# Even heads of the second attention: eight small exponents against one of 512 columns, with scaling and subtraction on other engines

## What was changed

For the even heads (`h == 0`) of blocks 1, 2 and 3 of each chunk, VectorE first multiplies the 512 score columns by `1/rms` into a tile in SBUF (`scaled`) and takes the maxima from there; GpSimd subtracts the maxima from the 512 columns in place; ScalarE makes one exponent of 512 columns without bias or scale, written with a stride to the even heads' places. Odd heads, and block 0's even heads, are as before. That is 24 of the 64 groups of eight exponents.

```diff
--- before.py
+++ after.py
@@ -514,6 +514,16 @@
 
             return ap.rearrange("p (q h) -> p q h", h=2)[:, :, h]
 
+        scaled = rope_s[:, 0].rearrange("p (q s) -> p q s", s=SEQ)
+
+        def together(j, h):
+
+            return h == 0 and j > 0
+
+        def over_keys(ap):
+
+            return ap.unsqueeze(2).to_broadcast([P, PAIRS, SEQ])
+
         def lag(b, j, back):
 
             return divmod(b * CHUNK_BLOCKS + j - back, CHUNK_BLOCKS)
@@ -824,6 +834,10 @@
                 if j == 0:
                     pool.wait_ge(q_rms_out, c + 1)
                 pool.wait_ge(att2_m_ready, (c * CHUNK_BLOCKS + j) * 2 + h + 1)
+                if together(j, h):
+                    pool.tensor_tensor(scaled, scaled, over_keys(heads_of(p_max[:, j % 2], h)),
+                                       ALU.subtract).then_inc(att2_b_ready, 1)
+                    return
                 pool.tensor_tensor(heads_of(p_neg[:, j % 2], h), heads_of(p_max[:, j % 2], h),
                                    heads_of(q_neg2[c % 2][:, j * HEADS:(j + 1) * HEADS], h),
                                    ALU.mult).then_inc(att2_b_ready, 1)
@@ -1833,6 +1847,10 @@
             def softmax_exp(c, j, h):
 
                 act.wait_ge(att2_b_ready, (c * CHUNK_BLOCKS + j) * 2 + h + 1)
+                if together(j, h):
+                    go(p_sc[:, j % 2].rearrange("p (q h s) -> p q h s", h=2, s=SEQ)[:, :, h], scaled,
+                       ACT.Exp).then_inc(att2_e_ready, 1)
+                    return
                 for p in range(PAIRS):
                     at = 2 * p + h
                     ins = go(p_sc[:, j % 2, at * SEQ:(at + 1) * SEQ], score_heads[h][:, p * SEQ:(p + 1) * SEQ],
@@ -2378,6 +2396,14 @@
             def scores_max(c, j, h):
 
                 dve.wait_ge(att2_s_done, (c * CHUNK_BLOCKS + j) * 2 + h + 1)
+                if together(j, h):
+                    dve.wait_ge(q_rms_out, c + 1)
+                    order(tt(scaled, score_heads[h][:].rearrange("p (q s) -> p q s", s=SEQ),
+                             over_keys(heads_of(q_rms2[c % 2][:, j * HEADS:(j + 1) * HEADS], h)), ALU.mult))
+                    order.wait()
+                    vec.tensor_reduce(heads_of(p_max[:, j % 2], h), scaled, AX_X,
+                                      ALU.max).then_inc(att2_m_ready, 1)
+                    return
                 vec.tensor_reduce(heads_of(p_max[:, j % 2], h), score_heads[h][:].rearrange(
                     "p (q s) -> p q s", s=SEQ), AX_X, ALU.max).then_inc(att2_m_ready, 1)
```

## The computation

```python
q = _rmsnorm(_rope(q), q_norm_w)
k = _rmsnorm(_rope(k), k_norm_w)
scores = jnp.einsum('bqgtd,bqgsd->bqgts', q, k) * scale
scores = jnp.where(mask[None, None, None], scores, NEG)
attn = jax.nn.softmax(scores, axis=-1)
out = jnp.einsum('bqgts,bqgsd->bqgtd', attn, v)
```

## Baseline

| | |
|---|---|
| time, median of 3 runs (lowest, highest) | 2179.22 us (2178.65, 2185.0) |
| the profiled execution's own time, its span | 2178.89 us, 2177.1 us |
| busy over the span: PE, PEld, DVE, ACT, POOL | 2085.6, 1605.9, 1481.7, 1253.4, 480.4 us |
| exponents of the second attention (L1838), both heads, all blocks | 512 of about 0.45 us, 160.2 us |
| maximum of 8 heads (L2381), 512 columns | 0.69 us |
| bias of 8 heads (L827), 8 columns | 0.21 us |
| one of ScalarE's copies or squares of 512 columns | 0.60 to 0.75 us |
| PE idle from 1780 to 1960 us, before the first score matmul (L1284) | 4.0 us in 5 waits, longest 0.8 |
| PE idle there before the transposes of the weights (L1328) | 2.0 us in 5 waits, longest 0.4 |

### Profiler output for the unedited kernel

How to read it: one execution, slowest core, us unless ns; L and a number is a source line. 1 busy time by engine, 2 the same in 40 slices (tenths; PEclk the granted TensorE clock), 3 DMA queues, 4 the chain that set the end, 5 groups by cost and what they waited for, 6 DMA issues and landing times.

```text
span 2177.1 us, 49864 instructions
## 1 busy us (share of the span) xinstructions
PE 2085.6 (96%) x19120; PEld 1605.9 (74%) x19120; DVE 1481.7 (68%) x2508; ACT 1253.4 (58%) x2722; POOL 480.4 (22%) x812
## 2 busy tenths in 40 slices
PE   6999999999999999999999999999889889999798
PEld 4777777777777777777777777877555567878675
DVE  4766666667666666766666666677566668888476
ACT  2555555555555555555555555454466559999865
POOL 4100000000010010001001001100567745565543
PEclk9999999999999999999999999999999979999899
DMA  3000000000000000000000000000000000000000
GB/s 106 4 2 3 2 3 3 2 4 2 4 2 3 3 2 4 2 3 2 4 2 4 4 2 4 2 1 1 1 1 2 2 2 4 4 4 4 3 10 14
DMA packets 58225, 12.44 MB, mean 6 GB/s; under 512 B 55183, under 2 KB 56911, under 8 KB 57807
## 3 DMA queue, kind: packets, MB, share of 16 engines
q1 hardware_dynamic: 58063, 10.15, 2.7%
HBM read 9.09 MB, written 1.05 MB: 5 GB/s over the span
## 4 chain that ended last, share of the span: by engine, by line
PE 79%; issue 8%; POOL 5%; ACT 5%; DVE 3%; SPq 0%; DMA 0%; POOLq 0%; DVEq 0%; ACTq 0%
PE bank L984 22%; PE bank L977 15%; PE bank L979 15%; PE bank L969 7%; PE bank L961 2%; PE bank L1289 2%; PE bank L1374 2%; POOL p_sc L747 1%; PE bank L1341 1%; PE bank L1375 1%; PE bank L1388 1%; PE bank L1169 1%; PE bank L1300 1%; PE bank L1328 1%; PE bank L1498 1%
## 5 line engine op out<-in xcount | busy, mean ns | idle before, releaser
L2062 DVE SCALAR_TENSOR_TENSOR prod_bd<-bank,neg_b,abar 128x450 f32<-128x450 f32 x684 | 468.5, 685 | 441.8 <-PE bank L984 429.8
L1572 ACT ACTIVATE ah_sb<-bank 128x450 f32<-128x450 f32 x684 | 373.8, 546 | 632.3 <-PE bank L979 632.0
L984 PE MATMUL bank<-ah_sb,w_s 128*128 128x450 f32 x1368 | 629.2, 541 | 0.0
L977 PEld LDWEIGHTS bank<-mix,h_sb 128*128 128x128 f32 x2736 | 466.2, 189 | 193.2 <-issue 178.6
L977 PE MATMUL bank<-mix,h_sb 128*128 128x150 f32 x2736 | 581.3, 294 | 0.7 <-ACT h_sb L1568 0.7
L979 PE MATMUL bank<-mix,h_sb 97*128 97x150 f32 x2736 | 574.6, 291 | 0.0
L1568 ACT ACTIVATE h_sb<-bank 128x512 f32<-128x512 f32 (+1 forms) x684 | 406.4, 595 | 66.1 <-PE bank L969 39.9
L979 PEld LDWEIGHTS bank<-mix,h_sb 97*128 97x128 f32 x2736 | 436.5, 190 | 0.0
L969 PE MATMUL bank<-w_hl,y_hl 128*128 128x512 f32 (+1 forms) x684 | 424.2, 621 | 7.2 <-DVE y_hl L2054 7.2
L2071 DVE TENSOR_REDUCE sT<-prod_bd 128x900 f32 (+1 forms) x342 | 372.7, 1090 | 40.5 <-DVE prod_bd L2062 16.2
L601 POOL COPY pT<-p_sc 75x144 f32<-75x144 f32 x172 | 52.0, 330 | 1033.3 <-PE bank L961 1027.1
(11 more groups left out here) (361 smaller groups left out, 2609.9 us busy)
## 6 DMA issues: line engine op xcount, KB each, us to landing
p_sc<-in_x_dram SPq DMA_DIRECT2D x42, 56.2 KB, 2.0
p_sc<-in_x_dram SPq DMA_DIRECT2D x44, 28.1 KB, 2.4
lat_w<-in_lat_w_dram SPq DMA_DIRECT2D x1, 1024.0 KB, 5.1
vw<-in_q_w_dram SPq DMA_DIRECT2D x1, 1024.0 KB, 5.6
out_dram<-hN SPq DMA_DIRECT2D x8, 128.0 KB, 2.0
rows<-in_rows_dram SPq DMA_DIRECT2D x1, 516.0 KB, 3.5
pT<-in_w_blocks_dram SPq DMA_DIRECT2D x1, 512.0 KB
vw<-in_e_w_dram SPq DMA_DIRECT2D x1, 512.0 KB, 5.3
```

What stands on the lines that cost most here:

```text
L977: nc.tensor.matmul(ah_ps[pair][:, at:at + 2 * V], h0_sb[:, k % 2, 0, chans], mix[:, 0], start=(q == 0), stop=False, skip_group_check=True)
L984: nc.tensor.matmul(z_ps[pair][:, 0:PAIR_V], w1_s[:], ah_sb[:, pair, :], start=True, stop=True).then_inc(z_done, 1)
L1572: nc.scalar.activation(ah_sb[:, pair, :], ah_ps[pair][:, 0:PAIR_V], ACT.Copy).then_inc(ah_ready, 1)
L2062: vec.scalar_tensor_tensor(prod[:, k % 2, pair].rearrange("p (j v) -> p j v", v=V), z_ps[pair][:, 0:PAIR_V].rearrange("p (j v) -> p j v", ...
```

## Forecast, written ahead of the run

The prediction took TensorE to bound the steady chunks of the second attention, with ScalarE's freed time nearly all off the path. It summed 2179.2 + 1.5 (third blocks) - 2.5 (last chunk) = 2178 us, range 2173 to 2183.

## On the chip

About level: a run takes 0.39% more time than it did.

| | before | after |
|---|---|---|
| time, median of 16 runs each (lowest, highest) | 2178.69 us (2171.22, 2185.31) | 2188.15 us (2183.47, 2192.11) |
| ratio, 95% interval | | 1.0039 (1.0027 to 1.0050) |
| span of the profiled execution | 2177.1 us | 2186.7 us |
| DVE, ACT, POOL busy over the span | 1481.7, 1253.4, 480.4 us | 1502.8, 1213.5, 500.4 us |
| exponents of the second attention | 160.2 us | 49.7 + 49.8 us of small ones, 15.2 us of wide ones |

The change made the kernel 0.39% slower, 8.5 us (5.9 to 10.9). The ratio is estimated from all the runs and not from the two medians, which lie 9.5 us apart. ScalarE's busy time did fall by 40 us. The new form cost what was expected on each engine, except that GpSimd's subtraction takes 1.05 us and not 0.95. The first fence shows groups of instructions in the attention of the kernel after (busy us, mean ns of one, idle us before).

A forecast was written before the change was run, and what follows sets the result against it.

The forecast's parts named there:

- the forecast of no change: Whole kernel: expected 2178 us, with a chance of 0.82 for a time within 0.3% of before.
- Who sets the pace: Steady chunk of second attention: TensorE, busy 33.08 of 34.30 us, sets the pace; its two stops (0.81, 0.40) don't shrink.
- The price of the crowded third block: Third block of a chunk: rope and division slip 0.4 to 1.4 us; charged 0.2 us a chunk, +1.5 us over seven.
- The gain of the last chunk: Last chunk: shorter exponents lie partly on the path; 0.7 to 1.0 us for each of three blocks, -2.5 us.
- The rival named for "slower": Every chunk: VectorE, busy 29.55 of 34.30 us, delays rope and scores 0.7 us in three phases, 2192 us; slower 0.07.

## Looking back

### Why the forecast of no change was wrong, and what made the kernel slower

The main cause is a standstill of VectorE. Once in a chunk it makes the first guess of the query's inverse root, 64 columns of int32 from SBUF to SBUF, 0.20 us. GpSimd's new subtraction (1.05 us where 0.21 stood) and VectorE's new scaling (0.69 us) in front of it delay GpSimd's division of 1024 columns by about 1.6 us. The division now covers that instruction, which doesn't finish before it: 1.30 us. The odd heads' maximum, bias and exponents come later with it, and TensorE's second stop in the chunk grows from 0.40 to 0.68 us. With the guess read from PSUM instead, in the middle of the same division, it took 0.23 us, the distance from chunk to chunk fell from 35.30 to 34.66 us (34.31 before the change), and the kernel took 2183.48 us, 1.0010 of before (0.9995 to 1.0025), where the change as made took 2188.15 us, 1.0039 (1.0027 to 1.0050).

- **Who sets the pace: right.** The forecast said that TensorE and not ScalarE sets the pace of a steady chunk, since the copy of the keys would start at the same moment even with an idle ScalarE. It does: TensorE's stop there went from 0.81 to 0.73 us only, though ScalarE's exponents lost 45.5 us (160.2 against 114.7). With the new form in blocks 1 and 2 alone, where little stands against the gain, the chunk distance was 34.40 us and not shorter. In the steady chunks ScalarE's freed time lies off the path.
- **The price of the crowded third block: the step that failed.** The forecast charged 0.2 us a chunk, 1.5 us in all, for a rope and a division that come 0.4 to 1.4 us late. The place was right and the lateness nearly (the rope 0.4 us, the division 1.6), but the term was five times too small: 0.99 us a chunk, 6.9 us over seven chunks. It counted how late each engine's work would come, and not that the late division would stop VectorE itself: 1.30 us instead of 0.20 in an instruction of which its rows show nothing.
- **The split of the 0.99 us.** With the standstill removed 0.64 us go, and 0.35 us stay. That remainder goes with VectorE's fuller program, which holds up the rope and with it TensorE's query matmuls (two of 0.23 us took 0.43; with the guess from PSUM it is one). A useless VectorE instruction of 512 columns in the kernel before cost 0.36 us a chunk, 2184.19 us in all (1.0016 of before). A useless GpSimd instruction of 1.15 us, which only moved the division, brought the standstill (1.23 us) and cost 0.43 us a chunk, 2182.59 us in all (1.0017 of before). With blocks 1 and 2 alone in the new form the distance was 34.40 us.
- **The gain of the last chunk: not shown.** The forecast took 2.5 us off for it. The two profiles agree with it at first sight (32.5 us against 34.6), but at clocks of 0.89 and 0.80. At 0.80 in both it is 34.3 (with the guess read from PSUM) against 34.6. With the new form in the last chunk alone the kernel took 2179.80 us, 0.9995 of before (0.9984 to 1.0005). Between 0.3 and 2.4 us remain possible.
- **The rival named for "slower": half right.** It was a rope delayed by 0.7 us in three phases of each chunk, 2192 us. In the first two phases the new form costs 0.1 us together at most; only in the third is there no room, and there the rope came 0.4 us late, and the standstill was the larger part.
- **What stays open.** 6.9 us less the 0.3 to 2.4 us of the last chunk is 4.5 to 6.6 us; the measured 8.5 us has an interval of 5.9 to 10.9. The two overlap only from 5.9 to 6.6, and 1.9 to 4.0 us of the 8.5 have no cause shown. In this pair of profiles about 5 us come from TensorE's clock, which rose to its upper level at about 1800 instead of 1786 us; the two had parted before the first changed instruction ran (1792.44). Whether the rise comes later on average with the change was not tested. In the four profiles with the new form in the first chunk it came at about 1795 to 1801 us, in the four without it at about 1781 to 1787, but these are single executions. The mean granted clock of the whole run was 0.985 on average in the 16 runs of the changed kernel and in 58 of the kernel before; this is a weak test, since the two profiled executions differ by only 0.001 in it.

The Trainium skill, page "SBUF — State Buffer", section "Who interferes with whom", describes the standstill: VectorE and GpSimd share one pair of SBUF ports as an exclusive lock. The lock concerns a VectorE tensor-scalar in a mode with both ports, or a VectorE instruction with two SBUF inputs against a GpSimd instruction that reads SBUF. The profile doesn't show an instruction's mode; in each case that the traces hold, the times agree. The tensor-scalar from SBUF to SBUF stood still (1.30 us), the form with two SBUF inputs too (1.33), the one from PSUM not (0.23). In the other direction, GpSimd's 0.21 us bias took 0.58 under a VectorE instruction with two SBUF inputs. Maxima and sums of 512 and 1024 columns kept their 0.69 and 1.21 us beside GpSimd.

### What to carry to other kernels

Work that is moved from a loaded engine to GpSimd also moves everything behind it in GpSimd's program. Look which VectorE instructions the moved ones will cover, and at where their operands lie: here a small one with SBUF on both sides took 1.30 us instead of 0.20, until GpSimd's division ended, while the same one took 0.23 us reading PSUM. Where two engines both look full, ask at each stop of the pacing engine whether the awaited work would start sooner if the other engine were idle. If not, as in the steady chunks here, freeing that engine buys nothing, and what the change adds elsewhere is lost.

### What the runs showed of the hardware that was not expected

- A VectorE instruction of 64 columns, 0.20 us beside no such division, took 1.30 us reading SBUF and 0.23 us reading PSUM, both during a GpSimd division of 1.90 us.
- The moment at which TensorE's clock rises is not the program's alone. It differed by about 13 us between the two profiled executions, whose rows in this stage up to it were the same, and what followed came about 5 us later. A difference of a quarter of a per cent can't be read from one profile's span here, but the distance of like rows within it (34.31 against 35.30 us, chunk after chunk) can.
